# A fused sparse and dense graph network on one core: late pairs of the second network moved to begin at the fifth sparse layer, slot norms in single steps, residuals kept as rows

### What does this kernel compute?

```python
def _cheb_layer(h, src, dst, dinv, W, b):
    hn = h * dinv[:, None]
    agg = jax.ops.segment_sum(hn[src], dst, num_segments=N_NODES)
    x1 = -(agg * dinv[:, None])
    return jnp.concatenate([h, x1], axis=-1) @ W + b
...
# first network: 128 -> 256 -> 256 -> 256 -> 256 -> 128
h = jnp.tanh(_cheb_layer(x, src, dst, dinv, W1, b1))
for _ in range(3):
    h = jnp.tanh(_cheb_layer(h, src, dst, dinv, W2, b2))
return _cheb_layer(h, src, dst, dinv, W3, b3)
...
# second network, 128 -> 128 three times
for i in range(N_LAYERS):
    e = edge_attr @ Wl[i] + bl[i]
    msg = jax.nn.relu(h[src] + e)
    agg = jax.ops.segment_sum(msg, dst, num_segments=n)
    h = ((1.0 + 0.0) * h + agg) @ W[i] + b[i]
    h = jnp.where(h >= 0, h, NEG_SLOPE * h)
return h
...
x = _layernorm(x + _L0_gnn_ref(x, src, dst, ...), axis=-1)
x = _layernorm(x + _L1_gnn_ref(x, edge_index, edge_attr_2, ...), axis=-1)
```

### What was edited?

It rearranges the plan and some tiles. The 15 late dense pairs are spread among L1 to L4 only. The 18 late GIN pairs are spread among L5, G1, G2 and the first steps of G3. The dense GIN computes in place: `y_t` takes every step of a pair instead of `y_t`, `u_t` and borrowed tiles, and the sum with the residual and its norm are made in the tile that was loaded. That tile is one of two of its own for the early pairs and one of four for the late ones, loaded two pairs ahead; in the early part the load of the next pair comes at the eighth slot of a pair instead of the sixth and waits until the pair that had the tile is stored. The slot norms of L5 and G3 are made over two blocks at a time in single steps that the plan puts up to three at a time between other pieces; VectorE adds the residual as rows out of PSUM into SBUF, and ScalarE scales in place when the norm is ready. The residuals come as rows out of tables that exist already, and the feature-major table with its stores falls away. The order of SyncE's loads and stores within a step is changed, and so are the places of the edge preparation in the early part.

```diff
-CHEB_SLOTS, CHEB_GAP = {L1: 0.5, L2: 0.5, L3: 0.5, L4: 0.5, L5: 0.5}, 0.8
-GIN_SLOTS, GIN_GAP = {G1: 1.0, G2: 1.0, G3: 1.0}, 1.0
+PREP_COLUMNS, PREP_X = 6, 20
+GROUPS = -(-BLOCKS // 2)
+SLOTS = {L1: 0.5, L2: 0.5, L3: 0.5, L4: 0.5, L5: 0.8, G1: 1.0, G2: 1.0, G3: 0.0}
+GAP = {L1: 0.8, L2: 0.8, L3: 0.8, L4: 0.8, L5: 1.0, G1: 1.2, G2: 1.2, G3: 1.2}
...
-def gin_slot(k, at, first, last):
+def gin_slot(k, at):
     out = [("gin", k, at // 2, at % 2)]
-    if k > first and at == 0:
+    if at == 9 and k + 1 in (EARLY, PAIRS):
+        out.append(("norm2", k))
+    if k not in (0, EARLY) and at == 0:
         out.append(("norm2", k - 1))
-    if at == 6 and k < last:
+    if k < EARLY - 1 and at == 8:
         out.append(("load_y", k + 1))
+    if EARLY <= k < PAIRS - 2 and at == 2:
+        out.append(("load_y", k + 2))
     return out
...
     for s in range(-3, BLOCKS + 2):
-        yield [("mm", ph, s - 1, 0), ("new", ph, s - 1, 0), ("in", ph, s), ("store_res", ph, s), ("scale", ph, s + 1),
-               ("gather", ph, s + 3), ("agg_split", ph, s)]
+        products = [("mm", ph, s - 1, 0), ("new", ph, s - 1, 0)]
+        sums = [("in", ph, s)]
+        yield [*(sums + products if ph == L5 else products + sums), ("load_late", ph, s + 1), ("load_res", ph, s - 1),
+               ("scale", ph, s + 1), ("gather", ph, s + 3), ("agg_split", ph, s)]
         yield [("mm", ph, s - 1, 1), ("new", ph, s - 1, 1), ("back", ph, s - 2), ("rows", ph, s - 2),
-               ("state_split", ph, s + 1), ("store_state", ph, s - 1), ("store_rows", ph, s - 2),
-               ("load", ph, s + 3), ("load_late", ph, s + 1)]
+               ("norm_slots", ph, s - 2), ("state_split", ph, s + 1), ("load", ph, s + 3), ("store_state", ph, s - 1),
+               ("store_rows", ph, s - 2)]
...
     for s in range(-4, BLOCKS + 2):
-        yield [("in", ph, s), ("store_res", ph, s), ("gather", ph, s + 4), ("load", ph, s + 2)]
+        yield [("in", ph, s), ("gather", ph, s + 4), ("load", ph, s + 2), ("load_res", ph, s - 1)]
         yield [("mm", ph, s - 1, 0), ("new", ph, s - 1, 0), ("load_late", ph, s + 1), ("store_state", ph, s - 1)]
-        yield [("back", ph, s - 2), ("rows", ph, s - 2), ("store_rows", ph, s - 2), ("scatter", ph, s - 2)]
-def sparse_parts(phases, steps, slots, gap):
+        yield [("back", ph, s - 2), ("rows", ph, s - 2), ("norm_slots", ph, s - 2), ("store_rows", ph, s - 2)]
...
-    steps = {"norm1": [], "norm2": []}
-    stored = {"norm1": "store_y", "norm2": "store_out"}
+    steps = {"norm1": [], "norm2": [], "norm_slots": []}
     out = []
     def put(what, count):
         out.extend(steps[what][:count])
         del steps[what][:count]
+    def begin(what, at):
+        put(what, None)
+        if what != "norm_slots":
+            steps[what] = [(what, *at, i) for i in range(NORM_STEPS + 2)]
+            steps[what].append(("store_y" if what == "norm1" else "store_out", *at))
+            return
+        ph, b = at
+        if ph not in NORMED or b % 2 == 0 and b + 1 < BLOCKS:
+            return
+        steps[what] = [(what, ph, b // 2, i) for i in range(NORM_STEPS + 1)]
+        for r in range(b - b % 2, b + 1):
+            steps[what] += [("scale_rows", ph, r), ("store_scaled", ph, r)]
...
     for piece in plan:
         what, *at = piece
+        if what in ("turn_z", "load_y") or (what == "gather" and at[0] == G1):
+            put("norm1", None)
+        if what == "load_y" or (what == "norm_slots" and at[0] == G3):
+            put("norm2", None)
+        if what == "gather" and at[0] == G1:
+            put("norm_slots", None)
         if what in steps:
-            put(what, None)
-            steps[what] = [(what, *at, i) for i in range(NORM_STEPS + 2)] + [(stored[what], *at)]
+            begin(what, at)
             continue
-        if what in ("turn_z", "load_y"):
-            put("norm1", None)
-        if what == "scatter" or (what == "gin" and at[1] == 4) or (what == "gather" and at[0] == L1):
-            put("norm2", None)
         out.append(piece)
         if what in ("dense", "gin", "split_x", "in", "agg_split", "state_split", "new", "rows"):
             put("norm1", 1)
             put("norm2", 1)
+            put("norm_slots", 3)
     for what in steps:
...
     prep = {(0, 1): ["check"], (1, 0): ["flag"], (1, 6): ["sort"]}
     for c in range(CHUNKS):
-        prep.setdefault(divmod(20 + 2 * c, 10), []).append(("runs", c))
-    prep.setdefault((PREP_COLUMNS - 1, 8), []).append("rows")
-    prep[PREP_COLUMNS, 0] = ["cast"]
-    prep[PREP_COLUMNS, 3] = ["columns"]
+        prep.setdefault(divmod(20 + 3 * c // 2, 10), []).append(("runs", c))
+    prep.setdefault((PREP_COLUMNS - 1, 9), []).append("rows")
+    prep[PREP_COLUMNS, 1] = ["cast"]
+    prep[PREP_COLUMNS, 4] = ["columns"]
     for b in range(BLOCKS):
-        prep.setdefault(divmod(10 * PREP_X + 3 * b, 10), []).append(("gather_x", b))
-        prep.setdefault(divmod(10 * PREP_X + 3 * b + 5, 10), []).append(("store_x", b))
+        prep.setdefault(divmod(10 * PREP_X + 7 * b // 2, 10), []).append(("gather_x", b))
+        prep.setdefault(divmod(10 * PREP_X + 7 * b // 2 + 12, 10), []).append(("store_x", b))
...
              for k in range(FIRST, PAIRS) for at in range(10)]
-    plan += spread(sparse_parts(range(G1), chebyshev_steps, CHEB_SLOTS, CHEB_GAP), slots)
+    plan += spread(sparse_parts(HIDDEN), slots)
     last = PAIRS - 1
-    plan += [("turn_z", last, 1), ("norm1", last), ("load_y", EARLY)]
-    slots = [(gin_slot(k, at, EARLY, last), []) for k in range(EARLY, PAIRS) for at in range(10)]
-    parts = list(sparse_parts(GIN, gin_steps, GIN_SLOTS, GIN_GAP))
-    before_scatter = len(parts) * 2 // 3
-    plan += spread(parts[:before_scatter], slots + [([("norm2", last)], [])])
-    for part, _ in parts[before_scatter:]:
+    plan += [("turn_z", last, 1), ("norm1", last), ("load_y", EARLY), ("load_y", EARLY + 1)]
+    slots = [(gin_slot(k, at), []) for k in range(EARLY, PAIRS) for at in range(10)]
+    parts = list(sparse_parts((L5, *GIN)))
+    alone = [i for i, (part, _) in enumerate(parts) if any(p[0] == "norm_slots" and p[1] == G3 for p in part)][0]
+    plan += spread(parts[:alone], slots)
+    for part, _ in parts[alone:]:
         plan += part
-    plan = with_norms(plan)
-    return plan
+    return with_norms(plan)
...
-        u_t = [sb(f"u_t{q}", [P, DB]) for q in range(2)]
...
+        y_in = [[sb(f"y_in{q}{v}", [P, DT, D]) for v in range(2)]
+                + [t[:, :].rearrange("p (j f) -> p j f", f=D) for t in x_t[q]] for q in range(2)]
...
-        chain_new = [sb(f"chain_new{q}", [P, ST, SR]) for q in range(2)]
...
+        res_rows = [t[:, :].rearrange("p (j f) -> p j f", f=D) for t in res]
+        normed = [new_rows[q][:, :, v * D:(v + 1) * D] for v in range(2) for q in range(2)]
         dst_chunk = flat(new_rows[0])[:, 0:CHUNK + 1].bitcast(i32)
         pads = flat(new_rows[0]).bitcast(i32)
...
+        def y_place(k):
+            return (k % 2, k - 2) if k < EARLY else (k % 4, k - 4 if k >= EARLY + 4 else
+                                                     max([j for j in range(EARLY) if j % 2 == k % 4], default=None))
...
             def load_y(k):
+                at, last = y_place(k)
                 for q, tiles, rows in dense_blocks(k):
                     sp.wait_ge(y_stored[q], 16 * (k + 1))
-                    if k >= EARLY:
+                    if last is None:
                         sp.wait_ge(z_ready, 2 * PAIRS)
-                    wait(sp, z2_ready, 2 * (k - 2) + q + 1)
-                    sp.dma_start(y_in(k, q)[:rows, :tiles, :],
-                                 dense_view(y_tab, k, q, tiles, rows)).then_inc(y_loaded[q][k % 2], 16)
+                    elif last >= 0:
+                        sp.wait_ge(out_stored[q][last % 2], 16 * (last // 2 + 1))
+                    sp.dma_start(y_in[q][at][:rows, :tiles, :],
+                                 dense_view(y_tab, k, q, tiles, rows)).then_inc(y_loaded[q][at], 16)
...
             def load_late(ph, b):
                 n = number(ph, b)
                 q = n % 2
-                if ph == L5:
+                if ph in (L5, G2, G3):
                     sp.wait_ge(mm_done, 2 * (n - 1))
                     load_state(ph, b)
-                if ph in (L5, G3):
-                    m = number(L1 if ph == L5 else G1, b)
-                    sp.wait_ge(res_out[m % 2], RES_OUT_AT[m])
-                    sp.wait_ge(new_ready, 2 * (n - 1))
-                    sp.dma_start(res[q][:, :], res_x[int(ph == G3), b]).then_inc(res_in[q], 16)
                 if ph == G2:
                     m = number(G1, b)
                     sp.wait_ge(chain_out[m % 2], CHAIN_OUT_AT[m])
                     sp.wait_ge(chain_mm, BLOCKS + b - 1)
                     sp.dma_start(chain_in[q], chain_x[b]).then_inc(chain_loaded[q], 16)
-            def store_res(ph, b):
-                if ph in (L1, G1):
+            def load_res(ph, b):
```

(189 more changed lines are left out.)

211 lines of the change are left out of this document (63 added, 148 removed).

### Where does the old version spend its time?

One profiled execution on the slowest core, in us unless ns is written; L12 is line 12 of the kernel. 1 busy time (PEld: TensorE's weight loads), 2 busy tenths in 40 slices (PEclk: granted clock), 3 DMA queues, 4 the chain that ended last, 5 costly groups with the idle time before them and its releaser, 6 DMA issues.

```text
span 3346.3 us, 39739 instructions
## 1 busy us (share of the span) xinstructions
PE 2928.8 (88%) x11833; PEld 1909.7 (57%) x11833; DVE 2061.3 (62%) x6028; ACT 1873.9 (56%) x3321; POOL 1402.2 (42%) x1315
## 2 busy tenths in 40 slices
PE   7999999949989999999999999998776998887663
PEld 4556666635656655567767767774443554444332
DVE  3897777736767753266656656647776666665543
ACT  4656666625656667676767767764443654443222
POOL 0003777777760000054344434424323553443776
PEclk9999999979999999999999999998888999998766
DMA  2222222225451246666656747654444875665332
GB/s 64 90 88 79 65 64 77 55 75 155 148 157 55 70 159 234 215 207 209 200 178 216 230 147 232 220 185 148 154 137 131 243 239 165 190 197 170 101 101 71
DMA packets 448371, 495.19 MB, mean 148 GB/s; under 512 B 45856, under 2 KB 352115, under 8 KB 448154
## 3 DMA queue, kind: packets, MB, share of 16 engines
q1 hardware_dynamic: 400156, 400.50, 36.9%
q0 software_dynamic: 48000, 92.14, 10.3%
HBM read 250.25 MB, written 242.43 MB: 147 GB/s over the span
## 4 chain that ended last, share of the span: by engine, by line
PE 49%; POOL 20%; DVE 11%; issue 10%; DMA 5%; ACT 5%; SPq 1%; POOLq 0%; DVEq 0%; ACTq 0%
PE mm L910 17%; PE pc L910 12%; PE pd L910 7%; POOL new_rows L777 6%; POOL of_dst L777 3%; POOL node_tab L782 3%; POOL of_src L777 3%; POOL got L777 2%; POOL out_x L782 2%; PE pa L1077 2%; PE pa L1075 2%; PE pb L900 2%; DVE agg L1528 2%; PE pb L905 2%; PE pa L905 2%
## 5 line engine op out<-in xcount | busy, mean ns | idle before, releaser
L777 POOL DMA_INDIRECT got<-h_tab,h_idx x400 | 429.8, 1074 | 1074.1 <-DMA h_tab<-new_rows 563.0
L1131 ACT ACTIVATE h_t<-mm,b_s 128x512 f32<-128x512 f32 x784 | 494.9, 688 | 140.7 <-PE mm L910 140.2
L910 PE MATMUL mm<-h_t,w_s 128*128 128x512 f32 x1176 | 540.4, 598 | 0.3 <-ACT h_t L1131 0.3
L1484 DVE TENSOR_TENSOR low<-h_t,high 128x1024 fp32r<-128x1024 f32 x196 | 238.3, 1216 | 316.0 <-ACT h_t L1131 315.9
L1129 ACT ACTIVATE high<-mm,b_s 128x512 fp32r<-128x512 f32 x392 | 247.4, 683 | 218.6 <-PE mm L910 218.6
L910 PE MATMUL mm<-high,w_hi 128*128 128x512 f32 (+1 forms) x784 | 346.4, 442 | 5.4 <-ACT h_t L1131 5.4
L910 PEld LDWEIGHTS mm<-h_t,w_s 128*128 128x128 f32 x1176 | 218.2, 193 | 228.0 <-issue 224.0
L777 POOL DMA_INDIRECT got<-g_tab,g_idx x200 | 212.0, 1060 | 232.2 <-DMA g_tab<-new_rows 97.1
L910 PE MATMUL mm<-high,w_lo 128*128 128x512 f32 (+1 forms) x784 | 308.6, 394 | 0.0
L1528 DVE TENSOR_TENSOR_SCAN agg<-keep,agg,pa 128x512 f32<-128x512 bf16 x125 | 159.6, 1277 | 131.6 <-PE pb L900 130.9
L782 POOL DMA_INDIRECT node_tab<-scatter_val,scatter_idx x100 | 109.4, 1094 | 309.2 <-DVE src_idx L1388 279.0
(11 more groups left out here) (229 smaller groups left out, 6758.2 us busy)
## 6 DMA issues: line engine op xcount, KB each, us to landing
state_x<-new SPq DMA_DIRECT2D x100, 512.0 KB, 2.9
h_tab<-new_rows SPq DMA_DIRECT2D x100, 512.0 KB, 4.0
state<-state_x SPq DMA_DIRECT2D x100, 512.0 KB, 4.4
g_tab<-new_rows SPq DMA_DIRECT2D x100, 256.0 KB, 4.3
x_t<-in_x_turned SPq DMA_DIRECT2D x97, 256.0 KB, 4.6
y_tab<-z_rows SPq DMA_DIRECT2D x97, 256.0 KB, 2.4
new<-y_tab SPq DMA_DIRECT2D x62, 256.0 KB, 3.3
out_x<-got SPq DMA_DIRECT2D x62, 256.0 KB, 3.8
```

The lines of the kernel that those rows point to most:

```text
L777: pool.indirect_dma_start(out=to, out_offset=None, in_=table, in_offset=bass.IndirectOffsetOnAxis(ap=index, axis=0)).then_inc(done, 16)
L910: last = pe.matmul(to[:, 0:cols], w, m, start=begin and i == 0, stop=end and i == len(weights) - 1)
L1131: last = act.activation(h_t[q][:, i, 0:c], mm[q][i][:, 0:c], ACT.Tanh, bias=bias[:, i:i + 1])
L1484: dve.tensor_tensor(out=low[q][:, :, 0:c], in0=h_t[q][:, :, 0:c], in1=high[q][:, :, 0:c].bitcast(f32), op=ALU.subtract).then_inc(h_low, 1)
```

### How long did it take before?

| | |
|---|---|
| time, median of 3 runs | 3355.43 us (3352.14 to 3362.44) |
| profiled execution: time, span | 3348.27 us, 3346.3 us |
| busy: TensorE, VectorE, ScalarE, GpSimd | 2928.8, 2061.3, 1873.9, 1402.2 us |
| granted TensorE clock, mean | 0.94 of full speed |
| fp32 products of the dense pairs, four groups of line 910 | 540.4 + 346.4 + 308.6 + 213.1 us for 49 pairs |
| ScalarE's row copies of L4 end, L5's are stored | 2247.8 us; 2293.2 to 2539.5 us |
| first and last scatter of G3 | 3102.5 and 3336.6 us |

### Did it help?

Change in run time: -4.4%.

| | before | after |
|---|---|---|
| time, median | 3357.56 us (3352.14 to 3362.44) | 3208.09 us (3203.31 to 3214.32) |
| profiled execution: time, span | 3348.27 us, 3346.3 us | 3205.56 us, 3203.7 us |
| busy: TensorE, VectorE, ScalarE, GpSimd | 2928.8, 2061.3, 1873.9, 1402.2 us | 2879.7, 2020.9, 1890.1, 1399.3 us |
| granted TensorE clock, mean | 0.94 | 0.955 |

The ratio of after to before is 0.9556, with an interval of 0.9532 to 0.958: 149 us less.

The account below looks back on a forecast made before the run. TensorE was taken as the limit until 2250 us, with gaps and lost clock behind and L5 held by its norms. The terms 65 - 110 - 35 - 15 + 10 = -85 gave 3270 us, within 3215 to 3345.

Parts of the forecast that it names:

- the early part does the same work: Early part, before L1: work unchanged, but the load that now waits for a store may cost 10 us.
- The feared cost: Early part, TensorE full: next pair's load waits for norm and store before it, losing 3 us or more in 31 pairs.
- The 3385 us given for that case: Total if early pairs lose 3 us or more each and gathers still hold L5; slower was given 0.12.
- The move of the pairs: Three late dense pairs go from L5 to L1 to L4, about 65 us longer; L5 takes three or four GIN pairs.
- The norm in L5: L5 is held by its norms: ScalarE waits 150.6 us for them, 25 times, while VectorE works through one chained run.
- L5's gain of 110 us: L5, with less TensorE work and the norm off its path, should need about 190 us instead of 300.
- the term of the loads: G1 and G2: late pairs' loads come earlier, ending TensorE waits up to 26 us in G2; part of the 35 gain.
- The whole stage was forecast at 35: G1 and G2: about a quarter of 18 GIN pairs leave, some 25 us of TensorE work, and loads come earlier; gain 35.
- G3: forecast -15: G3 keeps its 200 gathers and scatters, 198 us of GpSimd in 271, and loses the norm wait; gain about 15.

### Why was the prediction wrong: right direction, gain too small?

The forecast was 3270 us, a gain of 85; measured were 3208 us, a gain of 149. The main cause of the measured outcome is that waits inside the engines' in-order streams were taken away at three places; the move of dense pairs out of L5 and of GIN pairs into it, from which the forecast built its sum, won nothing by itself.

**The step that failed first: "the early part does the same work", put at +10 us.** The early part became 42 us shorter. The kernel before had a hole of 42.7 us in TensorE near 700 to 745 us, inside a window of 300 us in which it was busy only 236. SyncE stood up to 55.3 us at a store of gathered features that GpSimd hadn't fetched yet; the store of a dense block's rows came behind it, ScalarE could not write the next block's rows, and TensorE waited for ScalarE. The new places start the index work earlier (the first gather of features comes at 692.5 us instead of 718.8), put the store of the gathered features 12 slots behind the gather instead of 5, and leave 3.5 slots instead of 3 from one gather to the next; SyncE's longest wait at the store fell to 17.9 us. With the old places put back into the changed kernel the hole returned and the time rose by 52 us; with the new places alone in the kernel before it fell by 46 us. Both agree within their noise with the 42 us of the stage. The forecast took the early part as full, and as one long window it looks so (900 us busy in 975, 250 to 1225 us); the forty slices of the profile's page show one digit 4 among nines at exactly this place. The feared cost, that the next pair's load waits for the norm and the store of the pair before, did not show: TensorE is busy 299.67 of 300 us from 700 to 1000 us, GIN pairs and all. (The 3385 us given for that case isn't the forecast's sum with 31 times 3 us in it, which is 3353; some 30 us of L5's gain are taken off as well, without a size of their own.) Which of the three moves did it, the earlier index work, the later store or the wider spacing, was not separated.

**The move of the pairs: forecast as the core of the gain, measured as nothing.** Three dense pairs were said to add 65 us to L1 to L4 (85 us of work, 20 of it in gaps) and take 110 off L5, with the norm. L1 to L4 grew by 47.6 us: TensorE's busy time rose by 69.2 us and its idle time fell by 21.5. The gaps filled as forecast; the term that was too large is the work, as 2.8 pairs came in at about 25 us each where 28.7 were taken. L5 fell by 75.5. With these places put back and the rest kept, the kernel took 3205.3 us instead of 3208.1: L1 to L4 42 us less, L5 22 more, G1 and G2 25 more. The move only shifts TensorE's idle time from stage to stage:

| TensorE idle, us | before | changed | changed, places put back |
|---|---|---|---|
| L1 to L4 | 57.5 | 36.0 | 56.4 |
| L5 | 87.9 | 74.6 | 50.2 |
| G1 and G2 | 47.0 | 17.7 | 20.6 |
| whole kernel | 417.5 | 324.0 | 317.4 |

The error was to credit one difference (L5 gets shorter) to the move; most of it belonged to the norm. The 1.2 GIN pairs that moved into G3 were not put back in this comparison.

**The norm in L5: mechanism right, L5's gain of 110 us too large.** The forecast said that L5 was held by its norms, since ScalarE waited 150.6 us in 25 waits for the scales. That wait fell to 25.4 us. With the steps put together into one run over two blocks, L5 rose from 263.0 to 317.5 us and the kernel by 41 us; with the old places L5 is 21.6 us longer. The two, 54.5 and 21.6, come close to the 75.5 us of the stage. The work of VectorE is equal with steps and with one run (192 and 196 us); by the waits, what costs is that ScalarE stands in its order in front of the row scaling that frees the gather's tile. Much more was not to be had with this order of pieces: the forecast's sum left TensorE's work and the norm as L5's only limits, which by the marks is 228.5 us, but with no GIN pair placed in L5 either the stage still took 250.7 us. In its middle each block took 6.95 us in turns of ScalarE and TensorE, and 91 us of it lie in front of the first and behind the last stored rows.

**G1 and G2: the term of the loads was too small, 10 forecast, 39 measured.** The whole stage was forecast at 35 and gained 75.4. The 2.8 pairs that L5 took from it account for 25 us (422.5 against 397.6 us with the places put back). With the old loads put back as well it took 461.9 us, so the loads account for 39 us. The last 11 us were not isolated; 1.2 pairs went to G3, which at the same price would be an estimated 10 us. Of the loads the forecast counted only the direct waits for the late pairs' rows and said that these go because the rows are loaded earlier. Loading one pair ahead again changed nothing (3206.0 us). What held the loads back was SyncE: in front of them it stood 124.4 us, up to 14.4 at once, at the wait of another load, that of the slots' state, until the product of the block before last was done. In the kernel before, moving that one load a step later won 31 us by itself and took 34 off G1 and G2. And the loads act together with the places of the pairs:

| total, us | new loads | loads one pair ahead, state two steps ahead |
|---|---|---|
| new places of the pairs | 3208.1 | 3220.2 |
| old places of the pairs | 3205.3 | 3250.8 |

The old loads cost 12 us where G1 and G2 hold 12 pairs, and 45.5 where they hold 14.8. So the new places aren't useless: they would hide three quarters of that loss, but with the loads mended nothing is left to hide. With old loads and old places TensorE waited 36.6 us for these rows. The stage grew by 39 us, from 422.5 to 461.9: its gaps rose from 20.6 us (422.5 minus 401.9 busy) to 47.7 (461.9 minus 414.2), and for the rest its work ran slower at a granted clock of 0.94 instead of 0.98. The slower work can be seen behind one wait. Timeline of TensorE in the kernel before, first two groups of the slot's message in front of a wait, then the wait, then the same two groups behind it:

```profile
2993.12 1.12 PE L1075 MATMUL pa<-new,wl_s 3*128 3x512 f32 x2
2994.18 1.16 PE L1077 MATMUL pa<-ident,got 128*128 128x128 f32 x8
...
3001.65 0.66 PE L900 MATMUL mm<-ident,x_t 128*128 128x128 f32 x4 [3.31 <-DMA x_t<-y_tab]
...
3004.25 2.07 PE L1075 MATMUL pa<-new,wl_s 3*128 3x512 f32 x2
3006.25 2.08 PE L1077 MATMUL pa<-ident,got 128*128 128x128 f32 x8
```

After 3.31 us without work TensorE does about 1.5 us of turns at its old speed; then the same products take 2.07 and 2.08 us instead of 1.12 and 1.16. The granted clock is 1.00 from 2990 to 2998 us and 0.57 from 3002 to 3009 us: most of the work behind the wait ran at the lower of the two levels, 1.2 instead of 2.4 GHz. The Trainium skill, TensorE: Matmul & The Clock Gate, in its part on the HAM clock gate, says that the throttled clock is the default and that activity releases it. The trace agrees as far as it goes: the nearly doubled durations above come behind a stretch without work.

**G3: forecast -15, measured +3.** The wait for the norm there was off the path. GpSimd is busy 206.25 us with 200 gathers and scatters and has 57 us more in gaps of 0.3 us in front of them, 263 of 289.6 us; it waited only 10.7 us for rows to scatter, and in the chain that ended last its transfers and gaps without a named wait have 74% of the stage. ScalarE's wait for the scales even is 114.6 us in G3 now and costs nothing. With the norm in one run the stage took 282.2 us, not more. The forecast had GpSimd's 198 of 271 us before it and didn't count its gaps, so that it saw room where little was.

**What the parts sum to.** The preparation 46 to 52 us, the single steps 41, the loads 45.5 (with the old places, as the kernel before had them): 133 to 138 of 149. The sum is a guide and no proof: the prices were taken in different kernels, the price of the loads depends on the places of the pairs, and the norm put back wasn't quite the norm of the kernel before. The remaining 11 to 16 us were not traced to a part. They may belong to the 1.2 GIN pairs that went into G3, whose work hides there behind GpSimd, to the in-place GIN with its tiles, to the residuals as rows, which takes the feature-major store out of SyncE's order (SyncE waited 40.6 us for it in G1), and to the rest of SyncE's order. Of these none was tried alone.

### What carries over to other kernels?

Here one plan sets the order of every engine's stream, and moving work between stages won nothing, as TensorE's idle time moved along; what won was taking away waits. Look for the instruction at which an engine that only issues transfers stands, and at what is queued behind it. Read each slice of the profile's page that breaks a row of nines before calling a stage full, ask before forecasting a stage what it takes with nothing else in it, and read an issuing engine's own waits next to those of the compute engines. Undo each part alone, but also two together: a part that is worth nothing alone may only be hiding what another part has mended.

### What did the runs show of the hardware?

An indirect transfer of this kernel (128 rows) takes GpSimd about 0.95 us, some 1.4 to 1.9 us, and in front of it stands a gap of 0.30 us in which GpSimd waits for nothing that the profile shows. So the 200 of G3 need about 250 us, an estimate from 1.25 us each. Timeline of GpSimd in G3 of the changed kernel:

```profile
3039.36 0.96 POOL L799 DMA_INDIRECT out_x<-new_rows,scatter_idx  x1 [0.30 <-issue]
3040.62 0.96 POOL L799 DMA_INDIRECT out_x<-new_rows,scatter_idx  x1 [0.30 <-issue]
3041.88 0.97 POOL L794 DMA_INDIRECT got<-g_tab,g_idx  x1 [0.30 <-issue]
```
